# Attention: the keys of two heads packed into one product of probabilities and values

## The diff under test

A head has 77 keys. Before, each of the 8 heads is one transposed block of 77 rows (in a tile of 96), and the product with the values for a pair of heads is two heads times three matmuls, 24 a batch. After, the first 64 keys of two heads fill 128 rows ("main": three matmuls a pair), and the last 13 keys of both heads stand three times, each in a slot of 16, in a second tile of 96 rows ("tail": hi, hi and lo probabilities against hi, lo and hi values), which takes one matmul a pair: 16 a batch. GpSimd norms the main part in one instruction and each of the three tail copies in one more, into tiles of their own. The values of a batch go by ScalarE and VectorE into one tile (V_both) and from there by eight DMA transfers a batch into the two packed tiles. Their matmuls move ahead of the second score block, and the wait for their remainder stands ahead of the second pair of M matmuls. VectorE still makes the remainders of the values and of both transposed banks; that of the tail bank covers 32 rows.

```diff
@@ -54,7 +54,10 @@
 LN_EPS = 1e-5
 SCALE = DH ** -0.5
 MPAR = DC * GB * HK
-KP = 96
+KM = 64
+KX = 16
+KT = CK - KM
+KR = 3 * 2 * KX
 
 
 def wait(eng, sem, value):
@@ -174,8 +177,8 @@
     a.x_ahead = [sb(f"x_ahead{i}", [P, 2, D]) for i in range(2)]
     a.stats1 = sb("stats1", [P, 4 * GB * 6])
     a.M = [sb(f"M_{s}", [P, 2 * MPAR], F32R) for s in ("hi", "lo")]
-    a.PT = [sb(f"PT_{s}", [KP, H, N], F32R) for s in ("hi", "lo")]
-    a.V = [sb(f"V_{s}", [KP, 4, 4, DH], F32R) for s in ("hi", "lo")]
+    a.V_main = sb("V_main", [P, 2, 4, 2 * DH], F32R)
+    a.V_tail = sb("V_tail", [KR, 4, 2 * DH], F32R)
     a.ps_proj = [ps(f"ps_proj{i}", [P, 512]) for i in range(2)]
 
     a.ctx_in = sem("ctx_in")
@@ -429,7 +432,7 @@
 
                 nc.gpsimd.memset(f32(c.wq_lo[:, :, :]), 0.0).then_inc(zeroed, 1)
                 pool.wait_ge(wq_lo_done, 2)
-                for w in (*a.PT, *a.V):
+                for w in (a.V_main, a.V_tail):
                     nc.gpsimd.memset(f32(w[:]), 0.0).then_inc(zeroed, 1)
 
                 nc.gpsimd.memset(c.blank[:, 0:2 * D], 0.0).then_inc(c.blank_made, 1)
@@ -572,9 +575,14 @@
 
     with ExitStack() as ctx:
         sb, ps, sem = allocator(nc, ctx)
-        ctxb, xT, x_tok, M, PT, V = a.ctxb, a.xT, a.x_tok, a.M, a.PT, a.V
+        ctxb, xT, x_tok, M, V_main, V_tail = a.ctxb, a.xT, a.x_tok, a.M, a.V_main, a.V_tail
+        PT_main = [sb(f"PT_main_{s}", [P, 4, N], F32R) for s in ("hi", "lo")]
+        PT_tail = sb("PT_tail", [KR, 4, N], F32R)
+        V_both = sb("V_both", [CK, 2, H, DH], F32R)
         x1_tok = [sb(f"x1_tok{i}", [P, 2, D]) for i in range(2)]
         prob = [sb(f"prob{i}", [P, HK]) for i in range(2)]
+        in_main = [sb(f"prob_main{i}", [P, 4, 2 * KM]) for i in range(2)]
+        in_tail = [sb(f"prob_tail{i}", [P, 4, KR]) for i in range(2)]
         row_max = [sb(f"row_max{i}", [P, H]) for i in range(2)]
         row_sum = [sb(f"row_sum{i}", [P, H]) for i in range(2)]
         OT = [sb(f"OT_{s}", [P, 4, N], F32R) for s in ("hi", "lo")]
@@ -595,7 +603,8 @@
         score_done, V_done, PT_done, OT_done, out_done = (
             sem("score_done"), sem("V_done"), sem("PT_done"), sem("OT_done"), sem("out_done"))
 
-        V_hi, PT_hi, OT_hi, exp_done = sem("V_hi"), sem("PT_hi"), sem("OT_hi"), sem("exp_done")
+        V_read, PT_hi, OT_hi, exp_done = sem("V_read"), sem("PT_hi"), sem("OT_hi"), sem("exp_done")
+        V_in, tails_cleared, tails_normed = sem("V_in"), sem("tails_cleared"), sem("tails_normed")
 
         V_lo, PT_lo, OT_lo = sem("V_lo"), sem("PT_lo"), sem("OT_lo")
         max_done, sub_done, sum_done, inv_done = sem("max_done"), sem("sub_done"), sem("sum_done"), sem("inv_done")
@@ -636,6 +645,17 @@
                 def blank_rows(dram):
 
                     sp.dma_start(dram[SLOT_ROWS:ROWS, :], c.blank[:, :]).then_inc(c.blanked, 16)
+
+                def place_V(b):
+
+                    sp.wait_ge(V_lo, b + 1)
+                    wait(sp, OT_done, 2 * b)
+                    for j in range(2):
+                        sp.dma_start(f32(V_main[half(j), :, :, half(j)]), f32(V_both[0:KM, :, j::2, :])).then_inc(V_in, 16)
+                        for r, part in enumerate((0, 1, 0)):
+                            at = (2 * r + j) * KX
+                            sp.dma_start(f32(V_tail[at:at + KT, :, half(j)]), f32(V_both[KM:CK, part, j::2, :])
+                                         ).then_inc(V_in, 16)
 
                 def body(g, first, last):
                     for q in range(GB):
@@ -650,6 +670,7 @@
                             sp.wait_ge(a.x_split, b + 1)
                             sp.wait_ge(a.cb_split, b + 1)
                             load_x_side(sp, c, a, b + 2, par)
+                        place_V(b)
                         if not (last and q == GB - 1):
                             wait(sp, x1_done, 2 * b)
                             load_x(sp, c, a, b + 1, nxt)
@@ -667,9 +688,16 @@
                 def norm(b, i):
 
                     pool.wait_ge(inv_done, 2 * b + i + 1)
-                    pr = prob[i][:, :].rearrange("p (h k) -> p h k", h=H)
-                    nc.gpsimd.tensor_tensor(pr, pr, row_sum[i][:, :].unsqueeze(2).broadcast_to((P, H, CK)),
+                    wait(pool, PT_done, 4 * b + 2 * i - 2)
+                    pr = prob[i][:, :].rearrange("p (q a k) -> p q a k", q=4, a=2)
+                    scale = row_sum[i][:, :].rearrange("p (q a) -> p q a", a=2).unsqueeze(3)
+                    nc.gpsimd.tensor_tensor(in_main[i][:, :, :].rearrange("p q (a k) -> p q a k", a=2),
+                                            pr[:, :, :, 0:KM], scale.broadcast_to((P, 4, 2, KM)),
                                             ALU.mult).then_inc(normed, 1)
+                    tail = in_tail[i][:, :, :].rearrange("p q (r a k) -> p q r a k", r=3, a=2)
+                    for r in range(3):
+                        nc.gpsimd.tensor_tensor(tail[:, :, r, :, 0:KT], pr[:, :, :, KM:],
+                                                scale.broadcast_to((P, 4, 2, KT)), ALU.mult).then_inc(tails_normed, 1)
 
                 def body(g, first, last):
                     for q in range(GB):
@@ -691,6 +719,9 @@
                                         squares[:, tiles], c.rstd1[:, tiles], var1[:, 0:2 * GB], work1[:, 0:2 * GB])
                         pool.sem_inc(rstd_ready, 1)
 
+                for i in range(2):
+                    nc.gpsimd.memset(in_tail[i][:, :, :], 0.0).then_inc(tails_cleared, 1)
+                pool.wait_ge(tails_cleared, 2)
                 groups(pool, body)
                 pool.wait_ge(x1_stats, known2)
                 norm_of_stats(nc.gpsimd, linked(pool, rstd_chain, LN_AHEAD_STEPS * (GROUPS - 2)), c, 0, known2, var2[:, :], work2[:, :])
@@ -710,15 +741,15 @@
                 def attend_values(b):
 
                     pe.wait_ge(PT_lo, 4 * b + 4)
-                    pe.wait_ge(V_lo, b + 1)
+                    pe.wait_ge(V_in, 128 * (b + 1))
                     wait(pe, x1_done, 2 * b)
                     for k in range(2):
                         for pr in range(2):
-                            pair = 2 * k + pr
-                            last = products(nc, ps_o[k][:, pr * N:(pr + 1) * N], [
-                                (V[0][:, pair, 2 * j:2 * j + 2, :].rearrange("p a e -> p (a e)"),
-                                 V[1][:, pair, 2 * j:2 * j + 2, :].rearrange("p a e -> p (a e)"),
-                                 PT[0][:, 2 * pair + j, :], PT[1][:, 2 * pair + j, :]) for j in range(2)])
+                            pair, out = 2 * k + pr, ps_o[k][:, pr * N:(pr + 1) * N]
+                            products(nc, out, [(V_main[:, 0, pair, :], V_main[:, 1, pair, :],
+                                                PT_main[0][:, pair, :], PT_main[1][:, pair, :])], stop=False)
+                            last = nc.tensor.matmul(out, V_tail[:, pair, :], PT_tail[:, pair, :],
+                                                    start=False, stop=True)
                         last.then_inc(OT_done, 1)
 
                 def project_out(b):
@@ -730,6 +761,7 @@
 
                 def make_V(b, par, m_units):
                     pe.wait_ge(a.cb_split, b + 1)
+                    wait(pe, V_lo, b)
                     pe.wait_ge(a.M_lo, m_units)
                     out, hi = ps_proj[0][0:CK, :], ctxb[par][0]
                     products(nc, out, [(hi[:, 0, :], ctxb[par][1][:, :], c.wv_hi[:, 0, :], c.wv_lo[:, 0, :])],
@@ -741,9 +773,11 @@
                     pe.wait_ge(normed, 2 * b + i + 1)
                     for j in range(2):
                         wait(pe, PT_lo, 4 * b + 2 * i + j - 1)
-                        for h in range(4):
-                            lo = (4 * j + h) * CK
-                            last = nc.tensor.transpose(ps_pt[j][0:CK, h * P:(h + 1) * P], prob[i][:, lo:lo + CK],
+                        if j == 1:
+                            pe.wait_ge(tails_normed, 3 * (2 * b + i + 1))
+                        rows, probs = (P, in_main[i]) if j == 0 else (KR, in_tail[i])
+                        for pair in range(4):
+                            last = nc.tensor.transpose(ps_pt[j][0:rows, pair * P:(pair + 1) * P], probs[:, pair, :],
                                                        c.ident[:, :])
                         last.then_inc(PT_done, 1)
 
@@ -760,12 +794,13 @@
                             pe.wait_ge(a.M_lo, 2 * H * (g + 1))
                         scores(b, g, q, 0)
                         if not last:
-                            wait(pe, V_lo, 0 if first and q == 0 else b)
                             make_M_units(b, q, 0)
                         if not (first and q == 0):
                             attend_values(b - 1)
+                        make_V(b, q % 2, 2 * H * GROUPS if last else 2 * H + 4 * b + 1)
                         scores(b, g, q, 1)
                         if not last:
+                            pe.wait_ge(V_lo, b + 1)
```

(47 more changed lines are left out.)

## The program it belongs to

```python
# 32 batches of 256 tokens, 8 heads of 64, 77 context keys
q = (layernorm(x) @ Wq).reshape(b, n, HEADS, DIM_HEAD)
k = (context @ Wk).reshape(b, m, HEADS, DIM_HEAD)
v = (context @ Wv).reshape(b, m, HEADS, DIM_HEAD)
sim = jnp.einsum('bihd,bjhd->bhij', q, k) * SCALE
attn = jax.nn.softmax(sim, axis=-1)
out = jnp.einsum('bhij,bjhd->bihd', attn, v).reshape(b, n, HEADS * DIM_HEAD)
x = x + tanh(g_xattn[0]) * (out @ Wout + bout)
# then a mixture of 16 experts (2 per token) and a shared MLP on layernorm(x), which the change leaves alone
```

## The kernel as it stood

| | us |
|---|---|
| median of three runs (1043.82 to 1049.07) | 1043.92 |
| profiled execution, its own time | 1041.46 |
| its span | 1039.7 |
| TensorE matmuls busy, whole span | 929.4 (89%) |
| VectorE busy | 803.6 (77%) |
| ScalarE busy | 521.6 (50%) |
| GpSimd busy | 495.0 (48%) |

### Its profile

How to read it: one execution, slowest core, us unless ns; L and a number is a source line. 1 busy time by engine, 2 the same in 40 slices (tenths; PEclk the granted TensorE clock), 3 DMA queues, 4 the chain that set the end, 5 groups by cost and what they waited for, 6 DMA issues and landing times. The chain is left out here.

```text
span 1039.7 us, 21230 instructions
## 1 busy us (share of the span) xinstructions
PE 929.4 (89%) x6722; PEld 853.4 (82%) x6723; DVE 803.6 (77%) x1840; ACT 521.6 (50%) x1191; POOL 495.0 (48%) x604
## 2 busy tenths in 40 slices
PE   6699999999999999997799999988878788888873
PEld 5699999999999999987688888866867776777763
DVE  6899999999999999886698888983655653666653
ACT  6577777777777765543555544421333331333331
POOL 4346353545445454444245545541545553455554
PEclk8799999999999999999899999999999999999997
DMA  8213332222323211211534454457899964756640
GB/s 227 70 46 99 88 101 88 76 72 85 101 88 100 80 57 54 68 55 62 178 122 163 159 183 162 146 213 260 272 306 314 303 238 152 233 189 214 218 153 14
DMA packets 108328, 150.96 MB, mean 145 GB/s; under 512 B 21830, under 2 KB 72394, under 8 KB 108240
## 3 DMA queue, kind: packets, MB, share of 16 engines
q1 hardware_dynamic: 92880, 107.60, 34.0%
q0 software_dynamic: 15360, 42.24, 10.7%
HBM read 90.19 MB, written 65.90 MB: 150 GB/s over the span
## 5 line engine op out<-in xcount | busy, mean ns | idle before, releaser
L671 POOL TENSOR_TENSOR prob<-prob,row_sum 128x616 f32<-128x616 f32 x64 | 77.9, 1217 | 141.2 <-DVE row_sum L893 141.2
L75 PE MATMUL ps_h<-w_flat,eyT_hi 128*128 x320 | 97.9, 306 | 36.7 <-DVE eyT_lo L1648 29.7
L1529 POOL DMA_INDIRECT out<-prow x80 | 78.7, 984 | 83.4 <-DVE prow L1666 58.9
L1529 POOL DMA_INDIRECT rows_scratch<-prow x80 | 78.7, 984 | 82.3 <-DVE prow L1666 59.9
L1623 ACT ACTIVATE eyT_hi<-ps_ey 128x512 fp32r<-128x512 f32 x80 | 48.2, 603 | 131.7 <-PE ps_ey L1551 75.3
L1116 POOL DMA_INDIRECT rows_scratch<-row,slot x64 | 67.7, 1057 | 75.8 <-DVE row L1367 61.2
L75 PEld LDWEIGHTS ps_h<-w_flat,eyT_hi 128*128 128x128 f32 x320 | 61.6, 193 | 43.4 <-issue 43.4
L1666 DVE TENSOR_TENSOR prow<-ps_z,prow 128x512 f32<-128x512 f32 x80 | 54.8, 685 | 51.2 <-PE ps_z L77 34.9
L76 PE MATMUL ps_h<-w_flat,eyT_hi 128*128 x320 | 90.6, 283 | 0.0
L77 PE MATMUL ps_h<-w_flat,eyT_lo 128*128 x320 | 90.3, 282 | 0.0
L1648 DVE TENSOR_TENSOR eyT_lo<-ps_ey,eyT_hi 128x512 fp32r<-128x512 f32 x80 | 54.8, 686 | 43.8 <-ACT eyT_hi L1623 35.8
(11 more groups left out here) (284 smaller groups left out, 3426.2 us busy)
## 6 DMA issues: line engine op xcount, KB each, us to landing
prow<-rows_scratch SPq DMA_DIRECT2D x160, 258.0 KB
rows_scratch<-blank SPq DMA_DIRECT2D x34, 258.0 KB, 2.9
xT_raw<-in_xT SPq DMA_DIRECT2D x32, 256.0 KB, 4.4
x_tok<-in_x SPq DMA_DIRECT2D x32, 256.0 KB, 2.9
x_scratch<-x_tok SPq DMA_DIRECT2D x32, 256.0 KB, 3.2
row<-x_scratch SPq DMA_DIRECT2D x16, 512.0 KB, 4.0
x_ahead<-in_x SPq DMA_DIRECT2D x26, 256.0 KB, 4.2
w_raw<-in_W SPq DMA_DIRECT2D x16, 256.0 KB
```

The source lines that it names most:

```text
L75: nc.tensor.matmul(out, lh, rh, start=start and n == 0, stop=False)
L671: nc.gpsimd.tensor_tensor(pr, pr, row_sum[i][:, :].unsqueeze(2).broadcast_to((P, H, CK)), ALU.mult).then_inc(normed, 1)
L1529: pool.indirect_dma_start(dram, bass.IndirectOffsetOnAxis(target, 0), row[u][:, i, 0:columns], None, bounds_check=bound, oob_is_err=False) ...
```

## Measured

New time over old: 1.0105, so slower.

The kernel became slower: 1053.78 us median (16 runs) against 1042.37 us before (16 runs), ratio 1.0105, 95% interval 1.0079 to 1.013. The profiled execution took 1048.09 us with a span of 1046.4 us, where before it was 1041.46 and 1039.7 us.

A forecast was written before the change was run, and what follows sets the result against it. The prediction took VectorE to become the limit in the attention body, winning 8 us over 28 batches, plus 3 us from TensorE over the last four: together 11 us, giving 1033 us, 1025 to 1047 in 8 of 10 cases.

The forecast's parts named there:

- VectorE becomes the limit: Attention body: VectorE, at 94% behind a full TensorE, becomes the limit, so only about 2.1%, 0.3 us a batch, can be won.
- TensorE is relieved: Attention body: eight matmuls of 0.12 us fewer a batch, 0.95 us; TensorE alone would save about 0.65 us a batch.
- wider transposes: TensorE in the attention: 16 transposes stay but load 128 or 96 columns instead of 77; 0.3 us allowed.
- VectorE loses nothing: the same number of remainders over the same 512 columns.: VectorE in the attention body: its work stays the same, with unchanged remainder count and columns; about 14.05 us a batch.
- 0.3 us a batch over the body: Attention body: the gain once VectorE limits, about 2.1% or 0.3 us a batch, 8 us over 28 batches.
- The way to the other side: Attention loop: two TensorE waits and late values exceed the slack, 0.3 us a batch more, near 1054 us; slower given 0.15.
- 3 us won in the last group: Last group, which makes no M: VectorE has room (69 of 80 us), TensorE's 0.65 us counts, 3 us over four batches.
- GpSimd's longer norm hides behind the slack: GpSimd's norm grows from 1.2 to 2.2 us; TensorE's waits for last copy and values' remainder fit in its gained time.
- The transfers land in time: Values' packing in the attention: the eight transfers begin half a batch ahead of their use and should land in time.

## Looking back

### Why the prediction was wrong

The prediction was 1033 us, faster, from one round of work: TensorE saves time, VectorE becomes the limit, 0.3 us a batch is won. The kernel got 11 us slower. The main cause is one VectorE instruction: the remainder of the tail bank starts at partition 64 between instructions that start at partition 0, and that costs 0.48 us a batch, 12.5 us in all. With that remainder moved to partition 0 a batch took 13.78 us instead of 14.26, against 14.12 before the change. Point by point:

- **TensorE is relieved.** Right: eight matmuls of 0.12 us a batch went. The 0.3 us that the prediction allowed for wider transposes was not needed: eight transposes took 0.79 us from their first start to the start behind them (304.70 to 305.49) with 128 and 96 columns, and 0.79 us (302.80 to 303.59) with 77. The 1.03 us that the prediction read was the duration, which overlaps with the matmul behind.
- **VectorE becomes the limit.** Right: its waits for the scores, 4.2 us from 200 to 400 us, left the list of waits, and TensorE's wait for VectorE's remainder of the probabilities, ahead of its product with the values, grew from 3.1 to 8.5 us.
- **"VectorE loses nothing: the same number of remainders over the same 512 columns."** This is the step that failed, and it is the main cause. Count and columns are the same, but one remainder of each pair now covers partitions 64 to 95 between instructions that start at partition 0, and it overlaps with neither neighbour. From the start of a pair to the start of the instruction behind it VectorE takes 1.39 and 1.44 us where it took 1.16 and 1.19 us, 0.48 us a batch on the engine that is the limit: 12.5 us over the 26 batches from 1 to 26, which turns a gain of 8.8 us (26 times the difference of 14.12 and 13.78) into a loss of 3.7 us. With the lo copy moved to partitions 0 to 31 and all else left alone, a batch took 13.78 us instead of 14.26 and the kernel 0.32% less than before (ratio 0.9968, 0.9938 to 0.9997) instead of 1.05% more. With the second remainder of the old kernel cut to rows 64 to 76 and nothing else of the change, a batch took 14.49 us instead of 14.12 and the kernel 1.16% more. The Trainium skill, page "VectorE: DVE Perf Modes", section "Two Vector instructions with no wait between them", says that an instruction whose operands start in another group of 32 partitions than those of the last instruction in the same memory is held: "A held instruction starts only when every earlier Vector instruction has finished." By that rule the tail remainder and the instruction behind it are both held, and the traces agree: each of its two intervals is 0.12 us longer.
- **0.3 us a batch over the body.** The size of the gain was right for a kernel without the held instruction: 14.12 - 13.78 = 0.34 us.
- **The way to the other side, 1054 us.** The prediction's own unfavourable case ended near 1054 us, and 1053.78 us was measured, but that number is luck. It wanted TensorE's waits for GpSimd's last copy and for the values' remainder, and late values, to lengthen a batch by 0.3 us. A batch became 0.14 us longer; with one copy instead of three it took the same 14.26 us; and with the tail remainder at partition 0 and those waits left in place, 13.78 us.
- **3 us won in the last group.** Wrong: from batch 27 to the end of the attention the kernel took 1.1 us more, at full granted clock in both. The stretch that the prediction read, 400 to 480 us, holds two batches of the body as well; batch 28 begins at 431.9 us. Batches 28 to 31 make no M, so no engine is full, and the time is a chain from scores over norm to transposes. With one GpSimd copy of the last keys instead of three, the time from the row maximum of batch 27 to that of batch 31 was 52.8 us, with three 53.5 us, and before the change 51.9 us: the two copies are 0.7 of the 1.6 us lost there. The rest is read from the traces alone. The values' matmuls, five of 0.23 us, used to stand behind the second scores and fill TensorE's wait for the norm; moved ahead of them they should lengthen the chain by about what the eight matmuls save (1.14 us, 301.66 to 302.80 before the change, against 0.95). Before, TensorE's longest wait for the norm from 420 to 470 us was 0.4 us, in the first row; after, in 428 to 480 us, it waits for the main part and then again for the last copy, in the other three:

```profile
PEld ps_pt L746 <- POOL prob L671: 1.4, 5, 0.4
```

```profile
PE ps_pt L780 <- POOL prob_tail L699: 2.9, 7, 0.4
PEld ps_pt L780 <- POOL prob_main L694: 2.8, 5, 0.8
PE ps_pt L780 <- POOL prob_main L694: 1.7, 3, 0.6
```

  No run isolates the place of the values in the last group.
- **The first batch.** It was not looked at. It took 15.8 us instead of 12.0. With batch 0's values made in the old place it took 13.3 us, at a granted clock of 0.74 of full speed where the changed kernel had 0.78, so 2.5 of the 3.8 us are their place: nothing of an earlier batch fills TensorE while they are made ahead of the second scores. The other 1.3 us stay open between the clock and GpSimd's copies. With one copy instead of three batch 0 took 14.4 us, but at a granted clock of 0.88; that is still 2.4 us more than before the change, at 0.86, so the clock alone is not the 3.8 us.
- **GpSimd's longer norm hides behind the slack.** Right for the body: with one copy instead of three a batch took 14.26 us all the same. Not in the last group, where the two extra copies cost 0.7 us; for the first batch it stays open.
- **The transfers land in time.** Right, and barely. When batch 0's values were made late, 8.2 us passed from their remainder to the first product with them, and TensorE stood 6.1 us of it; in the changed kernel the same way has 9.0 us (303.97 to 312.94), and there TensorE waits for VectorE, not for the transfers.

Together, in the attention: +0.6 before its first row maximum, +3.8 in batch 0, +3.7 in the body, +1.1 at the end, 9.2 us. The prediction had -11 us, -8 in the body and -3 at the end; of the 20 us between the two, the held instruction is 12.5.

### What to carry to other kernels

An instruction's cost on a full engine is the distance to the next start, not its duration, and that distance depends on its neighbours: before packing data at an offset of partitions, give the VectorE instruction that touches it the same start partition as those around it, or order the slots so that the part it writes comes first. The trace of the kernel before already had the number: two remainders of the keys, 64 partitions each and on alternating halves, took 0.98 us (308 columns), two remainders of M with the same columns from partition 0 took 0.85 us:

```profile
298.38 0.85 DVE L232 TENSOR_TENSOR M_lo<-ps_proj,M_hi 128x308 fp32r<-128x308 f32 x2
...
303.13 0.98 DVE L232 TENSOR_TENSOR kT<-ps_proj,kT 64x308 fp32r<-64x308 f32 x2
```

And when work is moved along a fixed order, read the first and last rounds by themselves, because what it filled there may be a wait that the body hides.

### What the runs showed of the hardware

- A VectorE subtraction of PSUM and SBUF operands at partition 64, between instructions at partition 0, took 0.12 us more from the start ahead of it to its own (697 ns instead of 577) and 0.12 us more from its own to the next (720 ns instead of 598). With 13 rows instead of 32 it was 688 and 720 ns. At partition 0, with 32 rows, it was 582 and 598 ns.
- An instruction that writes over its own input was no slower for it: with 32 rows at partition 0 its follower came 0.60 us later, as after a remainder into a tile of its own.
- Eight transfers of 256-byte pieces within SBUF took the queue about 7 us to issue (0.7 us for each large one, 0.85 to 0.96 us for each of the small ones), and 8.2 us passed until TensorE could use the last of the data.
